# Splitting the normalization of layers two to four over three engines

### What is the reference?

```python
def _layernorm(x, axis=-1, eps=1e-05):
    m = jnp.mean(x, axis=axis, keepdims=True)
    v = jnp.var(x, axis=axis, keepdims=True)
    return (x - m) / jnp.sqrt(v + eps)
...
    # L2_gnn itself returns x + out @ Wout, so x enters twice there; L3_gnn adds its bias b to every row
    x = _layernorm(x + _L0_gnn_ref(x, edge_index, ...))
    x = _layernorm(x + _L1_gnn_ref(x, edge_weight, edge_attr_3, edge_index, ...))
    x = _layernorm(x + _L2_gnn_ref(x, edge_index, ...))
    x = _layernorm(x + _L3_gnn_ref(x, edge_attr_3, edge_index, W, b))
```

### What was edited?

In `l1`, `l2` and `l3` TensorE adds the old row into the bank of `z` (times two in `l2`), and multiplies the sums by a centring matrix, `ident - 1/F`, in place of the identity. The old row has zero mean already, since it is the output of a normalization, and in `l3` the bias is put in with its mean taken off. ScalarE copies `z` to `cent`, squares it, takes the root of variance and epsilon, and scales the four chunks. VectorE keeps one reduction (`variance`) and one reciprocal (`invert`). In `l1` and `l2` the result goes straight into `kept`, and the store to memory reads it there; the copy `keep_result` goes. On ScalarE the new stages stand behind `hidden1` in the list, and ahead of `move_weighted`.

```diff
--- before.py
+++ after.py
@@ -137,7 +137,7 @@
 
 
 WINDOWS = -(-NG // FEW)
-NORMS = {"l0": 13, "l1": 6, "l2": 6, "l3": 7}
+NORMS = {"l0": 13}
 
 
 class Chain:
@@ -265,6 +265,9 @@
         w2r = sb("w2r", [2 * F + 1, 384])
         bias0_all = sb("bias0_all", [P, F])
         b3_all = sb("b3_all", [P, F])
+        centring = sb("centring", [F, F])
+        ident2 = sb("ident2", [P, P])
+        eps_t = sb("eps_t", [P, 1])
         b3_mean = sb("b3_mean", [P, 2])
         b3_cent = sb("b3_cent", [P, F])
         guard = sb("guard", [2, P])
@@ -500,7 +503,7 @@
                 def move(g, s, k):
                     sp.wait_ge(S(f"{tag}_done"), g + 1)
                     sp.sem_inc(S("tick"), 1)
-                    sp.dma_start(by_dst[at, :, chunks(g), :], wide[:, s, :, 0:F]).then_inc(rows_res.sem(s), 16)
+                    sp.dma_start(by_dst[at, :, chunks(g), :], kept[:, chunks(g), F:2 * F]).then_inc(rows_res.sem(s), 16)
                 return move
 
             sp.wait_ge(S("swaps_used"), 1)
@@ -796,9 +799,16 @@
                 def f(g, s, k):
                     tick(S(f"{tag}_scanned"), g + 1)
                     tick(S(f"{tag}_zread"), g if tag == "l1" else g - 1)
+                    if tag == "l1":
+                        tick(rows_kept.sem(s), rows_kept.after(tag, s, k + 1))
+                    z = z_bank(tag, s)[:, 0:GC * F]
+                    pe.matmul(z.rearrange("p (c f) -> p c f", c=GC), (ident2 if tag == "l2" else ident)[:, :],
+                              kept[:, bass.ds(g * GC, GC), F:2 * F], start=True, stop=False)
+                    if tag == "l3":
+                        pe.matmul(z, ones[:, :], bias4[:, 1, :, :].rearrange("p c f -> p (c f)"), start=False, stop=False)
                     for c in range(GC):
-                        last = pe.transpose(z_bank(tag, s)[:, c * F:(c + 1) * F], agg[:, s, c * P:(c + 1) * P],
-                                            ident[0:F, 0:F])
+                        last = pe.matmul(z[:, c * F:(c + 1) * F], agg[:, s, c * P:(c + 1) * P], centring[:, :],
+                                         start=False, stop=(c == GC - 1))
                     last.then_inc(S(f"{tag}_z"), 1)
                 return f
 
@@ -1060,11 +1070,37 @@
                     act.copy(zs[:, s, :], psum[1 + s % 2][:, :]).then_inc(S(f"{tag}_moved"), 1)
                 return f
 
-            def radii(tag):
+            def radii0(g, s, k):
+                act.wait_ge(S("l0_var"), g + 1)
+                root(rad[:, s, 0:3, :], sums[:, s, 8:11, :], S("l0_rad"))
+
+            def move_z(tag):
+
+                def f(g, s, k):
+                    act.wait_ge(S(f"{tag}_z"), g + 1)
+                    need(act, S(f"{tag}_done"), g - FEW + 1)
+                    z = z_bank(tag, s)[:, 0:GC * F].rearrange("p (c f) -> p c f", c=GC)
+                    act.copy(cent[:, s, :, :], z)
+                    act.activation(sqr[:, s, :, :], z, ACT.Square).then_inc(S(f"{tag}_zread"), 1)
+                return f
+
+            def deviation(tag):
+
                 def f(g, s, k):
                     act.wait_ge(S(f"{tag}_var"), g + 1)
-                    first, n = (8, 3) if tag == "l0" else (11, 1)
-                    root(rad[:, s, 0:n, :], sums[:, s, first:first + n, :], S(f"{tag}_rad"))
+                    act.activation(rad[:, s, 0, :], sums[:, s, 2, :], ACT.Sqrt, bias=eps_t[:, :], scale=1.0 / F).then_inc(S(f"{tag}_rad"), 1)
+                return f
+
+            def scale_out(tag):
+
+                def f(g, s, k):
+                    act.wait_ge(S(f"{tag}_inverse"), g + 1)
+                    if tag == "l3":
+                        act.wait_ge(rows_out.sem(s), rows_out.after(tag, s, k))
+                    for c in range(GC):
+                        to = wide[:, s, c, 0:F] if tag == "l3" else kept[:, bass.ds(g * GC + c, 1), F:2 * F]
+                        last = act.activation(to, cent[:, s, c, :], ACT.Copy, scale=rad[:, s, 1, c:c + 1])
+                    last.then_inc(S(f"{tag}_done"), 1)
                 return f
 
             def radii4(g, s, k):
@@ -1072,15 +1108,7 @@
                 root(rad[:, s, 3, :], sums[:, s, 11, :], S("l0_rad4"))
 
             softmax_moves(0)
-            steps(act, [(radii4, 6), (radii("l0"), 5), (move_weighted("l0"), 0)])
-
-
-            def keep_result(tag):
-
-                def f(g, s, k):
-                    hold(S(f"{tag}_done"), g + 1)
-                    act.copy(kept[:, bass.ds(g * GC, GC), F:2 * F], wide[:, s, :, 0:F]).then_inc(S("results_kept"), 1)
-                return f
+            steps(act, [(radii4, 6), (radii0, 5), (move_weighted("l0"), 0)])
 
 
             def weight_col(g, s, k):
@@ -1103,13 +1131,13 @@
 
             for s in range(FEW):
                 act.wait_ge(rows_kept.sem(s), rows_kept.end("geo", s))
-            steps(act, [(weight_col, 0), (direct1, 1), (radii("l1"), 5), (keep_result("l1"), 6), (hidden1, 0)])
+            steps(act, [(weight_col, 0), (direct1, 1), (hidden1, 0), (scale_out("l1"), 7), (deviation("l1"), 6), (move_z("l1"), 5)])
 
 
             softmax_moves(1)
-            steps(act, [(radii("l2"), 5), (keep_result("l2"), 6), (move_weighted("l2"), 0)])
-
-            steps(act, [(radii("l3"), 6)])
+            steps(act, [(scale_out("l2"), 7), (deviation("l2"), 6), (move_z("l2"), 5), (move_weighted("l2"), 0)])
+
+            steps(act, [(scale_out("l3"), 8), (deviation("l3"), 7), (move_z("l3"), 6)])
 
         @block.vector
         def _(dve):
@@ -1394,8 +1422,7 @@
             link(v.tensor_tensor(wsc[:, :, :], wl0[:, :, :], fcr[:, :].unsqueeze(1).to_broadcast([2 * F, HEADS, F]), ALU.mult))
             link(v.tensor_reduce(wsr[0:2 * F, :], wsc[:, :, :], AX, ALU.add))
             v.tensor_scalar(mix0[:, :], mix0[:, :], 1.0 / HEADS, None, ALU.mult)
-            for n, b in enumerate((bias0_all, b3_all)):
-                v.tensor_copy(bias4[:, n, :, :], b[0:1, :].unsqueeze(1).to_broadcast([1, GC, F]))
+            v.tensor_copy(bias4[:, 0, :, :], bias0_all[0:1, :].unsqueeze(1).to_broadcast([1, GC, F]))
             r1 = w2r[:, 0:256].rearrange("p (u w) -> p u w", u=8)
             r0 = w2r[:, 256:384].rearrange("p (u w) -> p u w", u=8)
             v.tensor_copy(r1[:, :, 0:8], w2a[:, 128:192].rearrange("p (u v) -> p u v", u=8))
@@ -1405,9 +1432,13 @@
             v.tensor_scalar(r0[:, :, 0:8], w2a[:, 0:64].rearrange("p (u v) -> p u v", u=8), norm0 * c0, None, ALU.mult)
             v.tensor_scalar(r0[:, :, 8:16], w2a[:, 64:128].rearrange("p (u v) -> p u v", u=8), norm0 / norm1, None, ALU.mult)
 
+            v.tensor_scalar(centring[:, :], ident[0:F, 0:F], -1.0 / F, None, ALU.add)
+            v.tensor_scalar(ident2[:, :], ident[:, :], 2.0, None, ALU.mult)
+            v.memset(eps_t[:, :], EPS)
             link(v.tensor_reduce(b3_mean[:, 0:1], b3_all[:, :], AX, ALU.add))
             link(v.tensor_scalar(b3_mean[:, 1:2], b3_mean[:, 0:1], -1.0 / F, None, ALU.mult))
             link(v.tensor_scalar(b3_cent[:, :], b3_all[:, :], b3_mean[:, 1:2], None, ALU.add))
+            link(v.tensor_copy(bias4[:, 1, :, :], b3_cent[0:1, :].unsqueeze(1).to_broadcast([1, GC, F])))
             dve.sem_inc(S("weights_made"), 1)
 
             def squares(cent_t, sq, sm, chain):
@@ -1596,47 +1627,30 @@
 
             zrow = lambda tag, s: z_bank(tag, s)[:, 0:GC * F].rearrange("p (c f) -> p c f", c=GC)
 
-            def norm(tag):
+            def norm_rows0(g, s, k):
+                sm = lambda i: sums[:, s, i, :]
+                chain = Chain(dve, S("norm_step"), g * NORMS["l0"])
+                dve.wait_ge(S("l0_z"), g + 1)
+                yield from centre(zrow("l0", s), cent[:, s, :, :], sqr[:, s, :, :], sm, chain)
+                dve.sem_inc(S("l0_zread"), 1)
+                yield from spread_out(sm, chain)
+                dve.sem_inc(S("l0_var"), 1)
+
+            def variance(tag):
 
                 def f(g, s, k):
-                    sm = lambda i: sums[:, s, i, :]
-                    chain = Chain(dve, S("norm_step"), g * NORMS[tag] + after_layers(tag, NORMS))
-                    here = bass.ds(g * GC, GC)
-                    rows = cent[:, s, :, :]
-                    dve.wait_ge(S(f"{tag}_z"), g + 1)
-                    if tag == "l1":
-                        dve.wait_ge(rows_kept.sem(s), rows_kept.after(tag, s, k + 1))
-                    if tag == "l2":
-                        yield chain(v.scalar_tensor_tensor(rows, kept[:, here, F:2 * F], 2.0, zrow(tag, s), ALU.mult, ALU.add))
-                    elif tag != "l0":
-                        yield chain(v.tensor_tensor(rows, kept[:, here, F:2 * F], zrow(tag, s), ALU.add))
-                    if tag != "l0":
-                        dve.sem_inc(S(f"{tag}_zread"), 1)
-                    if tag == "l3":
-                        yield chain(v.tensor_tensor(rows, rows, b3_all[:, :].unsqueeze(1).to_broadcast([P, GC, F]), ALU.add))
```

(41 more changed lines are left out.)

### Where does the old version spend its time?

One profiled execution on the slowest core, in us unless ns is written; L12 is line 12 of the kernel. 1 busy time (PEld: TensorE's weight loads), 2 busy tenths in 40 slices (PEclk: granted clock), 3 DMA queues, 4 the chain that ended last, 5 costly groups with the idle time before them and its releaser, 6 DMA issues.

```text
span 3203.2 us, 34962 instructions
## 1 busy us (share of the span) xinstructions
PE 1531.3 (48%) x6325; PEld 1137.4 (36%) x6325; DVE 2417.1 (75%) x5789; ACT 340.1 (11%) x974; POOL 2109.5 (66%) x2109
## 2 busy tenths in 40 slices
PE   0111100044438886655555555555356655555553
PEld 0000000044425554444444444344222245554552
DVE  7777789988668888888888888655676776666664
ACT  0000002232211111010011001000021200000000
POOL 4577777577757661765555553477757777777776
PEclk9999855555555555555555555555565577677776
DMA  9411124577613332111111111122122210000000
GB/s 58 34 26 26 38 48 121 136 169 164 149 27 69 76 74 66 22 22 23 21 21 22 22 21 20 31 37 39 30 38 47 48 30 15 14 16 15 15 16 12
DMA packets 408368, 150.43 MB, mean 47 GB/s; under 512 B 326007, under 2 KB 382218, under 8 KB 408297
## 3 DMA queue, kind: packets, MB, share of 16 engines
q1 hardware_dynamic: 326128, 71.00, 12.9%
q0 software_dynamic: 62720, 39.11, 7.7%
q10 hardware_dynamic: 19448, 39.59, 3.7%
HBM read 67.42 MB, written 66.20 MB: 42 GB/s over the span
## 4 chain that ended last, share of the span: by engine, by line
DVE 32%; issue 27%; POOL 22%; PE 11%; DMA 3%; ACT 3%; DVEq 1%; ACTq 1%; POOLq 1%; SPq 0%
POOL row L591 12%; POOL out L605 9%; DVE late L1704 4%; DVE early L1234 3%; PE bank L862 3%; PE bank L853 3%; DVE early L1235 2%; PE bank L869 2%; DVE early L1591 2%; PE bank L709 1%; DVE msg L1711 1%; DMA row<-edge_x,win 1%; DVE msg L1714 1%; DVE sums L1415 1%; DMA row<-states,win 1%
## 5 line engine op out<-in xcount | busy, mean ns | idle before, releaser
L591 POOL DMA_INDIRECT row<-states,win x784 | 788.6, 1006 | 383.3 <-issue 221.5
L623 POOL DMA_INDIRECT row<-in_x,win x392 | 400.1, 1021 | 126.2 <-issue 115.5
L913 PE MATMUL bank<-late,zs 128*128 128x128 f32 x1568 | 281.7, 363 | 181.8 <-DVE late L1771 173.1
L913 PEld LDWEIGHTS bank<-late,zs 128*128 128x128 f32 x1568 | 273.8, 276 | 195.4 <-issue 195.4
L605 POOL DMA_INDIRECT out<-early,win_p x196 | 265.8, 1356 | 69.1 <-issue 56.5
L591 POOL DMA_INDIRECT row<-res_g,win x196 | 210.9, 1076 | 88.7 <-issue 51.1
L1591 DVE TENSOR_TENSOR_SCAN early<-flag,early,bank 32x512 f32<-32x512 f32 x192 | 241.9, 1260 | 27.2 <-issue 18.3
L605 POOL DMA_INDIRECT out<-row,win_p x196 | 202.7, 1034 | 89.7 <-issue 56.9
L591 POOL DMA_INDIRECT row<-edge_x,win x196 | 207.1, 1056 | 79.8 <-issue 51.8
L1767 DVE TENSOR_TENSOR early<-row,kept_g 128x2048 f32<-128x2048 f32 x49 | 112.4, 2294 | 182.2 <-DMA row<-states,win 182.2
L853 PE MATMUL bank<-ident,wcol 128*64 128x128 f32 x392 | 95.1, 423 | 300.2 <-ACT wcol L1088 287.0
(11 more groups left out here) (360 smaller groups left out, 3749.3 us busy)
## 6 DMA issues: line engine op xcount, KB each, us to landing
flag<-cont_d SPq DMA_DIRECT2D x196, 64.0 KB
states<-early SPq DMA_DIRECT2D x49, 256.0 KB, 2.4
row<-states,win POOLq DMA_INDIRECT x784
early<-in_x ACTq DMA_DIRECT2D x39, 320.0 KB, 3.6
states<-late ACTq DMA_DIRECT2D x39, 320.0 KB
out<-late ACTq DMA_DIRECT2D x39, 320.0 KB
row<-in_x,win POOLq DMA_INDIRECT x392
edge_x<-row SPq DMA_DIRECT2D x49, 128.0 KB
```

Source lines behind the costliest of these rows:

```text
L591: pool.indirect_dma_start(dest, None, tab, bass.IndirectOffsetOnAxis(win[:, turn, j, slot, c:c + 1], 0))\
L623: pool.indirect_dma_start(row[:, s, c, j * F:(j + 1) * F], None, x, bass.IndirectOffsetOnAxis(win[:, turn, j, s, c:c + 1], 0))\
L913: last = pe.matmul(psum[1 + s % 2][:, 0:P].rearrange("p (c e) -> p c e", c=GC), w3_d[:, q, :], v3[:, q, :, :], start=(q == 0), stop=(q == 15))
```

### How long did it take before?

| what | value |
|---|---|
| time, median of 3 | 3202.79 us (3202.44 to 3204.69) |
| time of the profiled execution | 3204.96 us |
| its span | 3203.2 us |
| VectorE busy | 2417.1 us (75%) in 5789 instructions |
| GpSimd busy | 2109.5 us (66%) in 2109 instructions |
| TensorE matmuls busy | 1531.3 us (48%) in 6325 instructions |
| ScalarE busy | 340.1 us (11%) in 974 instructions |
| chain that ended last | VectorE 32%, issue 27%, GpSimd 22%, TensorE 11%, DMA 3%, ScalarE 3% |

### What was expected?

The prediction took VectorE's layer-two group as the bound: 15.21 us, less 2.35 idle and 1.5 of steps, plus 0.6 idle, gives 12.0, saving 157 us; with 5 to 10 us from layer four, less lag, 3038 us, range 2985 to 3095.

### Faster or slower?

New time over old: 0.9729, so faster.

The kernel after took 3116.55 us (median of 4 runs, 3112.17 to 3121.2) beside 3202.61 us before: a ratio of 0.9729, interval 0.9718 to 0.9741. It is 86 us faster, and lies outside the range that was forecast.

What follows compares the result with a forecast made beforehand.

Steps and rivals of the forecast that it cites:

- The main cause: Layer two: ScalarE's root waits for VectorE's last small step, delaying wcol and TensorE; breaking this loop removes VectorE's 2.35 us idle.
- 3.2 us less, is 157 us over 49 groups: Layer two: a group falls from 15.21 to 12.0 us, which saves 157 us over 49 groups.
- The period before: Layer two: before the change one group follows the last after 15.21 us, 12.86 us busy and 2.35 us idle.
- The six steps taken off VectorE: Layer two: six steps of about 0.27 us leave VectorE, 1.5 us a group, leaving 11.35 us busy.
- Idle time came back: Layer two: the coupling's dependent steps have fewer steps woven between them, which returns 0.6 us of idle time a group.
- One more stage of lag costs a few us in each layer: Layers two, three and four: the one extra stage of lag costs a few us in each.
- TensorE and ScalarE have room: Layer two: TensorE gets about 1 us more a group and ScalarE about 1.5 us, both with room.
- GpSimd in layer two stays below the new period: Layer two: GpSimd's eight gathers, 7.45 us busy and some 2.5 us of issue, stay below 12 us a group.
- Layer three gets nothing or a few us: Layer three: held by the scatters that run beside it, it gains nothing or a few us.
- Layer four gains 5 to 10 us: Layer four: paced by GpSimd, whose scatters stretch beside VectorE's long multiply, which stays; only 5 to 10 us gained.
- The way to slower: Layer four: GpSimd waiting 4 us a group for the later row adds 196 us, giving 3240 us; chance of slower 0.04.

### Why was the prediction right in direction and wrong in size?

**The main cause** is as forecast: layer two lost 101 us, because the change broke a loop between the engines, and all the rest of the kernel took 17 us back. Before, ScalarE's list had a square root that waited for the last small step of VectorE's group, and only behind it the hidden layer and the next `wcol` (the edge weights of the next group). TensorE needs both for the products that VectorE reads, so these came late, and VectorE stood idle 2.25 of 15.20 us a group. With the loop broken alone, by letting the root, the last multiplication and the copy lag one group more, and no work moved, layer two took 633.6 us in place of 717.3 us, and the kernel was faster by 2.7% (ratio 0.9732), as with the whole change (0.9729; layer two 616.4 us). With the whole change, but VectorE's two small steps put at the end of its group, the kernel took 3363.61 us in one run, beside 3195.76 us for the kernel before.

**The step that failed: "3.2 us less, is 157 us over 49 groups".** Measured were 2.10 us in each of 48 intervals, 100.9 us. The forecast of 3038 us was 78 us too low, and 56 us of that are here (of the rest, 16 us are layer four, with a forecast gain of 5 to 10 us and 8 us more measured, and 4.7 us the way to layer three). The 56 us have three parts.

- *The period before was taken from the steady part.* 15.21 us holds once the root stands in ScalarE's way, which it does from the sixth group on. The first groups of the kernel before run without it, as the timeline shows (VectorE's first radial product of a group): the fourth starts 12.65 us ahead of the fifth, and later ones are 15.05 us apart:

```profile
1326.82 1.81 DVE L1704 TENSOR_TENSOR late<-bank,late 128x768 f32<-128x768 f32 x2
...
1339.47 1.80 DVE L1704 TENSOR_TENSOR late<-bank,late 128x768 f32<-128x768 f32 x2
...
1369.34 1.82 DVE L1704 TENSOR_TENSOR late<-bank,late 128x768 f32<-128x768 f32 x2 [0.92 <-PE bank L869]
...
1384.39 1.82 DVE L1704 TENSOR_TENSOR late<-bank,late 128x768 f32<-128x768 f32 x2 [0.92 <-PE bank L869]
```

  The mean of the stage was 14.94 us: 0.27 us times 48, 13 us. One interval too many is another 3 us.

- *The six steps taken off VectorE were counted at their full durations, 1.5 us.* They were worth 0.91 us of busy time (12.88 us a group with the loop broken alone, 11.97 us after), 0.15 us each. Woven between other steps, a small one starts before the one ahead has ended, and the next one before its own end. In the kernel before, a small step of 0.27 us started at 1700.07 and the next step 0.20 us later; at another place the distance is 0.07 us for a step of 0.16 us:

```profile
1700.27 0.43 DVE L1694 TENSOR_TENSOR late<-late 128x96 f32<-128x96 f32 x2
...
1709.64 0.16 DVE L1440 TENSOR_SCALAR sums<-sums 128x4 f32<-128x4 f32 x1
1709.71 1.75 DVE L1714 TENSOR_REDUCE msg<-late 128x48 f32<-128x1536 f32 x1
```

  What such a step costs is nearer to the distance between starts than to its duration. This is 0.6 us a group, 28 us.

- *Idle time came back: 0.6 us were put on it, 0.96 us measured.* The dependent steps of the coupling (VectorE's work on the messages) wait for one another, and the steps that had filled these waits are gone. This is 0.36 us a group, 17 us; with the parts before, and a rest of -5 us, these are the 56 us (4 us of the rest: after the change the mean of the stage, 12.84 us, is 0.09 us below the steady 12.93 us). So of the 0.91 us of work that VectorE lost, only 0.4 us a group show in the time: 633.6 us with the loop broken alone against 616.4 us after, 17 us in all. The kernel with the loop broken alone is nevertheless as fast as the whole change, because the change gives most of these 17 us back: 4.7 us on the way to layer three, and about 9 us in layers three and four, by the medians of the kernels with the change everywhere and in layer two only.

**"One more stage of lag costs a few us in each layer": so only in layer four, and the sum of the forecast put it at nothing.** Behind the last multiply of layer four 4.9 us were lost; layer three took 0.6 us more. Where layer two ends 4.7 us were lost, but with the lag kept and TensorE's new work for `z` left out it was 0.5 us, so these are TensorE's.

**TensorE and ScalarE have room: right,** though TensorE's new work was mis-sized: "about 1 us more a group" was 2.07 us, since `z` went from 0.63 us to 0.79 and 1.91 us. With the old transposes put back into layer two of the kernel after (this leaves out the old row and the centring there), the layer took the same 616.4 us. The cost shows where the layer ends: the way to layer three grew by 4.7 us, and by 0.5 us with the transposes. ScalarE gained 1.0 us of busy time a group, where 1.5 us were forecast.

**GpSimd in layer two stays below the new period: right.** After the change it was busy 8.2 us a group (202.39 of 320 us), and with 2.5 us of issue that is below 12.84 us; VectorE had no wait for a gathered row. The forecast's 7.45 us came from a window that ran on past the end of layer two.

**Layer three gets nothing or a few us: right,** it got nothing (321.9 and 322.5 us for its softmax, messages and sums). GpSimd's 196 scatters that run beside it took 293.0 us from the first to the last before and 294.9 us after; that they hold the layer is argued from this and was not tried by itself.

**Layer four gains 5 to 10 us: there was no gain.** From the first to the last long multiply it took 3.5 us more, which is within what this stretch varies by with the same code (553.4 and 537.3 us), and 4.9 us more behind the last multiply. The 4.9 us are the change's: this part took 55.0 us in all three kernels with the old normalization and 59.9 to 60.3 us in all three with the new. GpSimd has no gathers left to do there, and waits for the row that ScalarE scales one stage later (2.37 and 1.98 us in two of the waits). With the change kept in layer two alone, the kernel had a ratio of 0.9702, in place of 0.9729. Within the layer the scatters stayed as long as they were (1.43 us on average over 400 us, before and after), as did the long multiply beside them, 2.29 us. That this multiply sets the layer's pace, and not the small steps, is argued from this; no run changed it.

**The way to slower,** GpSimd waiting 4 us a group for the new, later row, did not come in the steady part of layer four: in one group of the kernel after ScalarE had scaled the rows at 2865.88, and GpSimd, busy with gathers until 2869.29, began their scatter at 2869.60.

### What carries over to other kernels?

Before the work that a change takes off the busiest engine is counted, look for what ends that engine's idle time, and follow it back through the lists of the other engines: a wait that stands ahead of unrelated work in an in-order list can cost more than the work. A one-stage longer lag, which costs no instruction, gave here what the whole change gave. Count a small step that is woven among others by the distance between starts and not by its duration, and the period of a stage by its whole length divided by its groups.

### What did the runs show of the hardware?

- Four fp32 transposes of a 32x128 block took 0.63 us on TensorE at a granted clock of 0.50, the 1.2 GHz level (kernel before, layer two); the same four blocks as fp32 matrix multiplications are eight instructions and took 1.91 us, three times as long (kernel after). The Trainium skill, "TensorE: Matmul & The Clock Gate", Terms, calls the transpose mode four times faster for fp32; these rows agree in direction, with 3.0.

```profile
1706.06 0.63 PE L800 MATMUL bank<-ident,early 32*128 32x32 f32 x4
```

- A scatter of GpSimd took 2.98 us where 0.98 us is usual. It began 0.19 us behind VectorE's multiply of 2.29 us, which reads both operands from SBUF, and ended 0.88 us after the end of it. While VectorE's transpose of 2.31 us, which has one operand, ran right behind, the next scatter took 0.98 us. The Trainium skill, "SBUF — State Buffer", Who interferes with whom, says that a VectorE instruction with two SBUF inputs contends with a GpSimd instruction that reads SBUF, and calls the port pair that they share an exclusive lock; the trace agrees, the scatter reading its row numbers from SBUF. That this is the cause was not tried by a run.
